# Second attention of a two-layer block: scores computed a second time with keys on partitions, in place of turning the exponentials

**Profiler page.** One profiled execution on the slowest core, in us unless ns is written; L12 is line 12 of the kernel. 1 busy time (PEld: TensorE's weight loads), 2 busy tenths in 40 slices (PEclk: granted clock), 3 DMA queues, 4 the chain that ended last, 5 costly groups with the idle time before them and its releaser, 6 DMA issues.

```text
span 1102.7 us, 17906 instructions
## 1 busy us (share of the span) xinstructions
PE 814.6 (74%) x4768; PEld 611.0 (55%) x4768; DVE 911.6 (83%) x3310; ACT 352.1 (32%) x695; POOL 558.4 (51%) x547
## 2 busy tenths in 40 slices
PE   4686867868777878776877786608744779999987
PEld 2465656647555656565666565408722445656655
DVE  4999999999999999999999999413556667787762
ACT  1121222212221222221222222102213667788731
POOL 3666766766766766667667576053177112020020
PEclk9698887888887888887888888858968799999999
DMA  9100000000000000000000000006311111221001
GB/s 274 52 1 0 0 0 0 0 1 1 1 0 0 0 0 1 1 0 0 0 0 1 1 0 1 1 38 165 86 37 59 61 64 60 78 72 65 0 1 38
DMA packets 31528, 31.96 MB, mean 29 GB/s; under 512 B 3456, under 2 KB 27136, under 8 KB 30336
## 3 DMA queue, kind: packets, MB, share of 16 engines
q1 hardware_dynamic: 29184, 25.20, 7.2%
q0 software_dynamic: 2304, 6.29, 1.9%
HBM read 23.62 MB, written 7.86 MB: 29 GB/s over the span
## 4 chain that ended last, share of the span: by engine, by line
DVE 57%; PE 28%; issue 4%; DMA 4%; POOL 3%; ACT 2%; SPq 1%; DVEq 1%; ACTq 0%; POOLq 0%
DVE top L1152 26%; DVE rest L1163 25%; PE ps L852 6%; PE ps L882 6%; PE ps L901 5%; DMA ring<-parts_d 3%; PE ps L1040 2%; PE ps L1049 2%; PE ps L911 1%; POOL dispatched L471 1%; PE ps L802 1%; POOL xn_all L483 1%; PE ps L789 1%; DVE xn_all L1115 1%; ACT s_sb L569 1%
## 5 line engine op out<-in xcount | busy, mean ns | idle before, releaser
L247 POOL TENSOR_SCALAR mask<-s_sb,top,peak 128x256 f32<-128x256 f32 x252 | 304.9, 1223 | 224.0 <-DVE top L1152 209.9
L1152 DVE MAX8 top<-rest 128x8 f32<-128x256 f32 x768 | 267.4, 408 | 0.0
L1163 DVE MATCH_REPLACE8 rest<-top,rest 128x256 f32<-128x256 f32 x512 | 203.2, 406 | 0.0
L569 ACT ACTIVATE s_sb<-ps 128x1024 f32<-128x1024 f32 x64 | 65.6, 1025 | 359.1 <-PE ps L852 314.2
L852 PE MATMUL ps<-qk_all,q_st 128*128 (+1 forms) x512 | 172.0, 495 | 4.4 <-POOL q_st L358 1.2
L866 PE MATMUL ps<-qk_all,k_st 128*128 (+1 forms) x512 | 160.1, 396 | 11.3 <-POOL mask L247 11.2
L869 PEld LDWEIGHTS ps<-neg_ident,mask 128*128 128x128 f32 x1024 | 158.6, 195 | 14.9
L869 PE MATMUL ps<-neg_ident,mask 128*128 128x128 f32 x1024 | 158.3, 278 | 0.0
L852 PEld LDWEIGHTS ps<-qk_all,q_st 128*128 128x128 f32 x512 | 122.1, 251 | 45.5 <-issue 24.6
L911 PE MATMUL ps<-ident,ot_sb 128*128 128x128 f32 x128 | 32.8, 347 | 140.3 <-DVE xn_all L1187 139.8
L901 PE MATMUL ps<-pt_sb,v_st 128*32 128x256 f32 x1024 | 135.2, 387 | 1.3 <-POOL v_st L392 0.5
(11 more groups left out here) (122 smaller groups left out, 1004.2 us busy)
## 6 DMA issues: line engine op xcount, KB each, us to landing
ring<-parts_d SPq DMA_DIRECT2D x24, 192.0 KB
ring<-parts_d SPq DMA_DIRECT2D x8, 576.0 KB
ring<-in_w SPq DMA_DIRECT2D x16, 256.0 KB, 5.5
ring<-in_w POOLq DMA_DIRECT2D x16, 256.0 KB, 3.9
parts_d<-hT SPq DMA_DIRECT2D x48, 64.0 KB, 2.5
dispatched<-zero_rows SPq DMA_DIRECT2D x1, 1280.0 KB, 9.3
xg<-dispatched SPq DMA_DIRECT2D x4, 320.0 KB, 4.9
expert_out<-y_sb SPq DMA_DIRECT2D x16, 80.0 KB, 2.5
```

What stands on the lines that cost most here:

```text
L247: engine.tensor_scalar(mask[:, hp, u, :], s_sb[:, hp, u, :], top[:, hp, u, TOPU - 1:TOPU], peak[:, hp, u:u + 1], ALU.is_lt, ALU.add).then_ ...
L569: nc.scalar.activation(s_sb[:, hp], ps_scores0, ACT.Copy).then_inc(scores_saved, 1)
L1152: nc.vector.max(top[:, hp, u, 8 * r:8 * r + 8], src[:, u, :]).then_inc(tops_done if last else top_step, 1)
L1163: nc.vector.match_replace(rest[:, u, :], top[:, hp, u, 8 * r:8 * r + 8], src[:, u, :], NEG).then_inc(top_step, 1)
```

**Timings so far.**

- time, median of 3 runs: 1103.77 us (1103.54 to 1104.02)
- span of the profiled execution: 1102.7 us
- busy, whole span: TensorE 814.6 us (74%), VectorE 911.6 us (83%), ScalarE 352.1 us (32%), GpSimd 558.4 us (51%)
- busy, 1000 to 1040 us (second attention): TensorE 40.0, VectorE 31.5, ScalarE 32.3, GpSimd 2.0 us
- mean granted TensorE clock: 0.853 of full over the span; 1.00 from 920 to 1060 us

**Task.**

```python
# x: (8, 256, 128); 16 heads of 8; rope turns pairs of q and k
def L1_attn(x):                       # x is layernorm(x)
    q = rope((x @ Wq.T + bq).reshape(B, S, H, D).transpose(0, 2, 1, 3))
    k = rope((x @ Wk.T + bk).reshape(B, S, H, D).transpose(0, 2, 1, 3))
    v =      (x @ Wv.T + bv).reshape(B, S, H, D).transpose(0, 2, 1, 3)
    attn = softmax(einsum('bhqd,bhkd->bhqk', q, k) / sqrt(D))
    out = einsum('bhqk,bhkd->bhqd', attn, v)
    return out.transpose(0, 2, 1, 3).reshape(B, S, E) @ Wo.T + bo
...
x = x + L0_attn(layernorm(x)); x = x + L0_moe(layernorm(x))
x = x + L1_attn(layernorm(x)); x = x + L1_ffn(layernorm(x))
```

**Patch.**

- The scores are computed twice from the same stacks: queries on partitions for the maximum alone, and, two steps later (`LAG = 2`), keys on partitions for the exponentials. Before the second product a matmul with `sel` (minus one, 12 partitions) puts minus the row maximum, split into three bfloat16 parts, into the same PSUM bank.
- GpSimd splits the maxima (`split_peaks`), TensorE turns them (`turn_peaks`), ScalarE copies them (`save_pkT`).
- ScalarE exponentiates one head, 128x512, from PSUM straight into the operand of the value product. The turning of the exponentials and both copies of the turned ones are gone, and the negated maxima on VectorE too.
- The value product of a step is issued as a whole (`sum_values1`: both key tiles, four heads each) in place of two halves.
- The stacks are loaded by step (4 loads, 288 KB together) into 8 slots, in place of by batch into 2. The products read 72 partitions of them in place of 128, so the clearing of the others is left out.

```diff
 # queue of loads
-                    rows = b % 2 * 2 * HEADS
-                    for a in range(PARTS):
-                        sp.dma_start(stack[a * STACK // PARTS:(a + 1) * STACK // PARTS, rows:rows + HEADS, :],
-                                     parts_d[b, 0, a].unsqueeze(0).to_broadcast([PARTS, HD, HEADS * SEQ])).then_inc(stack_in, 16)
...
+                    for g in range(GROUPS):
+                        it = b * GROUPS + g
+                        if it >= SLOTS1:
+                            sp.wait_ge(st_done, JH * (it - SLOTS1 + 1))
+                        if it >= 2:
+                            sp.wait_ge(stack_in[it % 2], 16 * 4 * (it // 2))
+                        row = it % SLOTS1 * JH
+                        ts = slice(g * JH * SEQ, (g + 1) * JH * SEQ)
+                        for a in range(PARTS):
+                            sp.dma_start(stack[a * STACK // PARTS:(a + 1) * STACK // PARTS, row:row + JH, :],
+                                         parts_d[b, 0, a, :, ts].unsqueeze(0).to_broadcast([PARTS, HD, JH * SEQ])).then_inc(stack_in[it % 2], 16)
...
 # GpSimd
+            def split_peaks(h, p):
...
+                nc.gpsimd.tensor_tensor(pk[:, p, 0], peaks, zeros, ALU.add).then_inc(pk_step, 1)
+                pool.wait_ge(pk_step, 3 * it + 1)
+                nc.gpsimd.tensor_tensor(pk_left[:], peaks, pk[:, p, 0], ALU.subtract).then_inc(pk_step, 1)
+                pool.wait_ge(pk_step, 3 * it + 2)
+                nc.gpsimd.tensor_tensor(pk[:, p, 1], pk_left[:], zeros, ALU.add).then_inc(pk_step, 1)
+                pool.wait_ge(pk_step, 3 * it + 3)
+                nc.gpsimd.tensor_tensor(pk[:, p, 2], pk_left[:], pk[:, p, 1], ALU.subtract).then_inc(pk_done, 1)
 # ScalarE
-                for u in range(4):
-                    nc.scalar.activation(e_sb[:, hp, u, :], src[:, u, :], ACT.Exp,
-                                         bias=negm[:, hp, u:u + 1], scale=SCALE).then_inc(exp_done, 1)
+                for j in range(JH):
+                    act.wait_ge(st_done, JH * it + j + 1)
+                    nc.scalar.activation(pt1[p][:, j].rearrange("p a n -> p (a n)"), ps[:, 4 + j % 2, :], ACT.Exp, scale=SCALE)\
+                        .then_inc(pt_done[1], 1)
+            def save_pkT(h, p):
...
+                nc.scalar.activation(pkT[:, p, :], ps_pkT, ACT.Copy).then_inc(pkT_saved, 1)
 # TensorE
+            def scores1(h, p, hp):
...
+                if since(h, p, 1):
+                    pe.wait_ge(max_done, 2 * it + hp - 1)
...
+            def turned_scores(h, p, hp):
+                it = 2 * h + p
+                if hp == 0:
+                    pe.wait_ge(pkT_saved, it + 1)
+                for jj in range(2):
+                    j = 2 * hp + jj
+                    if hp or since(h, p, 1):
+                        pe.wait_ge(pt_done[1], JH * it + j - 1)
+                    q, k = stacked(h, p, j)
+                    nc.tensor.matmul(ps[:, 4 + jj, :].rearrange("p (a n) -> p a n", a=KT), sel[:, j, :],
+                                     pkT[:, p, :].unsqueeze(1).to_broadcast([PEAKS, KT, SEQ]), start=True, stop=False, skip_group_check=True)
+                    for kt in range(KT):
+                        mm = nc.tensor.matmul(ps[:, 4 + jj, kt * SEQ:(kt + 1) * SEQ], k[:, kt * P:(kt + 1) * P], q,
+                                              start=False, stop=(kt == KT - 1), skip_group_check=True)
+                    mm.then_inc(st_done, 1)
+            def turn_peaks(h, p):
+                it = 2 * h + p
+                pe.wait_ge(pk_done, it + 1)
...
+                for qt in range(KT):
+                    mm = nc.tensor.matmul(ps_pkT[:, qt * P:(qt + 1) * P], pk[:, p, :, :, qt].rearrange("p a j -> p (a j)"), ident_b[:],
+                                          start=True, stop=True)
+                mm.then_inc(peaks_T, 1)
+            def sum_values1(h, p):
...
+                for kt in range(KT):
+                    for j in range(JH):
+                        mm = nc.tensor.matmul(ps_o[32 * j:32 * j + 32, :], v_st[:, kt, j, :], pt1[p][:, j, kt, :],
+                                              start=(kt == 0), stop=(kt == KT - 1), skip_group_check=True)
 # one step of TensorE, second attention
+                def step(h, p):
+                    s, k, v, t = back(h, p, LAG), back(h, p, 1), back(h, p, LAG + 1), back(h, p, LAG + 2)
+                    for hp in range(2):
+                        if live(s[0]):
+                            turned_scores(*s, hp)
+                        if live(h):
+                            scores1(h, p, hp)
+                    if live(k[0]):
+                        turn_peaks(*k)
+                    if live(v[0]):
+                        sum_values1(*v)
+                    if live(t[0]):
+                        turn_back(1, 2 * t[0] + t[1])
 # VectorE
-                nc.vector.tensor_scalar(negm[:, hp, :], row_max[:, :, hp], -SCALE, None, ALU.mult).then_inc(neg_done, 1)
-            def save_pt(it, hp):
-                nc.vector.tensor_copy(pt_sb[:, hp, 1].rearrange("p a n -> p (a n)"), ps[:, 5, :]).then_inc(pt_done_v, 1)
...
-            def clear_slot(e):
```

More of the change, by code:

```diff
@@ L43 @@
 STACK = PARTS * PARTS * HD
+SLOTS1 = 8
+PEAKS = PARTS * JH
+LAG = 2
 def build(nc, x, w0, bqk0, bv0, bo0, gate, w1, w2, w5, bqk1, bv1, bo1, ffw1, ffb1, ffw2, ffb2,
-          ident_d, neg_ident_d, hmask_d, cos_d, sin_d, triu_d, rev_d, spill_d, out):
+          ident_d, neg_ident_d, hmask_d, cos_d, sin_d, triu_d, rev_d, spill_d, sel_d, out):
     with ExitStack() as ctx:
@@ L110, in build @@
         neg_ident = sb("neg_ident", [P, P])
-        row_max = sb("row_max", [P, 4, 2])
-        negm = sb("negm", [P, 2, 4])
+        row_max = sb("row_max", [P, 2, 2, 4])
+        pk = sb("pk", [P, 2, PARTS, JH, KT], BF16)
+        pk_left = sb("pk_left", [P, JH, KT])
+        pkT = sb("pkT", [PEAKS, 2, SEQ], BF16)
+        sel = sb("sel", [PEAKS, JH, P], BF16)
+        ident_b = sb("ident_b", [P, P], BF16)
         s_sb = sb("s_sb", [P, 2, 4, SEQ])
@@ L190, in build @@
         ff_done, added = sem("ff_done"), sem("added")
-        part_made, left_made, parts_out, stack_zeroed, stack_in = (sem(n) for n in (
-            "part_made", "left_made", "parts_out", "stack_zeroed", "stack_in"))
+        part_made, left_made, parts_out = (sem(n) for n in ("part_made", "left_made", "parts_out"))
+        stack_in = pair("stack_in")
         stored = sem("stored")
@@ L222, in build, with back, live, since @@
         ps_o = ps[:, 6, 0:SEQ]
+        ps_pkT = ps[0:PEAKS, 6, SEQ:2 * SEQ]
         ps_ctx = ps[:, 7, 0:SEQ]
+        def back(h, p, n):
+            return h + (p - n) // 2, (p - n) % 2
+        def live(h):
+            return not isinstance(h, int) or 0 <= h < ITERS // 2
+        def since(h, p, n):
+            return not isinstance(h, int) or 2 * h + p >= n
         def staggered(a, b):
@@ L314, in _ @@
                     sp.wait_ge(parts_out, 16 * 2 * PARTS * (b + 1))
[L315 to L318, removed]
-                    rows = b % 2 * 2 * HEADS
-                    for a in range(PARTS):
-                        sp.dma_start(stack[a * STACK // PARTS:(a + 1) * STACK // PARTS, rows:rows + HEADS, :],
-                                     parts_d[b, 0, a].unsqueeze(0).to_broadcast([PARTS, HD, HEADS * SEQ])).then_inc(stack_in, 16)
-                    sp.dma_start(stack[0:STACK, rows + HEADS:rows + 2 * HEADS, :],
-                                 parts_d[b, 1].rearrange("a d n -> (a d) n").unsqueeze(0).to_broadcast([PARTS, PARTS * HD, HEADS * SEQ]))\
-                        .then_inc(stack_in, 16)
+                    for g in range(GROUPS):
[9 more added lines that the diff above has]
+                                         parts_d[b, 0, a, :, ts].unsqueeze(0).to_broadcast([PARTS, HD, JH * SEQ])).then_inc(stack_in[it % 2], 16)
+                        row += SLOTS1 * JH
+                        sp.dma_start(stack[0:STACK, row:row + JH, :],
+                                     parts_d[b, 1, :, :, ts].rearrange("a d n -> (a d) n").unsqueeze(0).to_broadcast([PARTS, PARTS * HD, JH * SEQ]))\
+                            .then_inc(stack_in[it % 2], 16)
             with sp.Fori(0, CHUNKS) as c:
@@ L441, in serve0 @@
                 stage_v(0, ITERS - 1)
+            def split_peaks(h, p):
+                it = 2 * h + p
+                if since(h, p, 2):
+                    pool.wait_ge(peaks_T, it - 1)
+                pool.wait_ge(max_done, 2 * it + 2)
+                peaks = row_max[:, p].rearrange("p a u -> p (a u)").rearrange("p (j q) -> p j q", q=KT)
+                zeros = zero_rows[:, 0:JH * KT].rearrange("p (j q) -> p j q", q=KT)
+                nc.gpsimd.tensor_tensor(pk[:, p, 0], peaks, zeros, ALU.add).then_inc(pk_step, 1)
[5 more added lines that the diff above has]
+                nc.gpsimd.tensor_tensor(pk[:, p, 2], pk_left[:], pk[:, p, 1], ALU.subtract).then_inc(pk_done, 1)
             def serve1():
@@ L445, in serve1 @@
```

(237 more changed lines are left out.)

35 lines of the change are left out of this document (16 added, 19 removed).

**Effect.** The edit cost 4.2% of the run time.

The changed kernel takes 1150.51 us (1146.82 to 1152.68, 4 runs) against 1103.89 us (1103.54 to 1105.79): a ratio of 1.0415, 95% interval 1.0393 to 1.0438. It is slower by 46.6 us; the forecast was 32 us faster.

A forecast was written before the change was run, and what follows sets the result against it. TensorE, without long pauses, was taken to bound the second attention: 38 us from shorter steps plus about 10 from an earlier start, less about 10 for lag and 6 for stalls, gains 32: 1072 us, 1055 to 1090 in 8 of 10.

The forecast's parts named there:

- The exchange of turning products for a second score product is nearly even: Second attention, TensorE: turning products of 2.3 us a step go, second scores, peak products and tiny turns of about 2.2 come.
- a step will take 4.9 us in place of 6.1: Second attention: 32 steps fall from 6.1 to 4.9 us each, 38 us in all, including 7.6 us of load waits.
- a slow start: The clock's start in the second attention, counted with GpSimd stalls and address work as about 6 us lost together.
- Address work: Addresses for twice as many stacked operands, counted with GpSimd stalls and the clock's start as about 6 us lost together.
- Sixteen value products in one go cost what eight did: Second attention, TensorE: sixteen value products one behind another take 1.08 us, as eight in the loop; saves about 1 us a step.
- Neither ScalarE nor VectorE will hold TensorE: Second attention: ScalarE drops to 4 exponentials of some 0.60 us, VectorE loses its copies, so neither holds TensorE.
- The stage starts about 10 us earlier because the first load is smaller: Ahead of the second attention: the first stack load is a quarter as large, so the stage starts about 10 us earlier.
- The 10 us set against it for two more steps of lag: Second attention: filling and draining two more steps of lag loses about 10 us.
- The strongest way to a slower kernel: 128 small stack loads deliver one step per 7 us at best: stage 224 us, kernel near 1120; slower overall given 0.09.

**Why the prediction was wrong.**

The main cause of the slowdown is TensorE's clock. The change leaves TensorE mostly products over few partitions: the score products (72) and the peak product (12) fill about 6.0 of the 8.6 us of a slow step (993.83 to 999.82 us). It takes out the turns of the exponentials, which used 128. Though TensorE is busy 169.63 of 170 us between 900 and 1070 us, its granted clock there is 0.64 of full, where the kernel before had 1.00 from 920 to 1060 us. Padding the stacks to 128 partitions with zeros, with the clearing that this needs, brought the clock to 0.99 and the kernel from 1150.5 to 1099.8 us; padding the peak product alone, to 1.00 and 1098.4 us; both, to 1093.5 us. The stacks alone give back 51 us, more than the whole loss of 46.6 us.

Point by point:

- The exchange of turning products for a second score product is nearly even, and a step will take 4.9 us in place of 6.1: this is the step that failed. It priced the new products by rows of the kernel before, taken at full clock, and took that clock for granted; the clock entered only as a slow start, within 6 us for the whole stage. The step took 7.47 us.
- Even at full clock the step was mis-sized: 5.74 us with both operands on 128 partitions. The term missing was work on TensorE's sequencer, which derives two stack rows from registers for each head, now twice a step. Address work was named, but only as a part of those 6 us. With the loop written out, so that all addresses and counts waited for are constants, quiet steps fell to 4.45 us and the kernel from 1093.5 to 1076.6 us. That this is within 4.6 us of the forecast 1072 is partly luck: the quiet step is shorter than forecast, and waits for the loads of the stacks bring the mean step back to 5.23 us.
- So the forecast missed by 78.5 us: padding both operands gave back 57.1 us, the loop written out 16.9 us more, and 4.6 us are left.
- Sixteen value products in one go cost what eight did: right at full clock (1.07 us), and was lost to half clock inside the stage (1.93 us).
- Neither ScalarE nor VectorE will hold TensorE: nearly right. With both operands on 128 partitions the first peak product of a step waits some 0.26 us for ScalarE's copy of the turned maxima.
- The stage starts about 10 us earlier because the first load is smaller: the first score product came 7.1 us earlier. About right. The 10 us set against it for two more steps of lag were not measured by themselves.
- The strongest way to a slower kernel is that the many small loads cannot be delivered in time: this was the wrong rival. In the changed kernel no such load holds up a step once the first two have come; it became a wait (9.9 us in 100) only once the quiet steps were down to 4.45 us.

What was wrong was not the score products' 72 partitions by themselves. Taking 72 in place of 128 in the kernel before changed nothing (1105.84 us, ratio 0.9998, clock 1.00), probably because its turns were still there. In the changed kernel 128 partitions in either of two kinds of product, the stacks or the peak product, were enough to hold the clock. The value products, on 128 partitions by 32 columns in every step, did not hold it up. How much of a step must be tall was not tried.

By the Trainium skill, "TensorE: Matmul & The Clock Gate", section "The HAM clock gate", the clock follows how busy the engine has been, and pauses close it. The trace does not agree with that alone: the changed kernel shows 0.37 us of pause in 170 us and a clock of 0.64, the same kernel with padded stacks 5.97 us in 120 us and 0.99. A long pause did lower the clock here too: with both operands padded and the loop written out, the clock was 0.50 from 996 to 998 us, behind 3.99 us of waiting for a load, and a peak product took 0.63 in place of 0.38 us.

**What to carry to other kernels.**

When a change swaps tall products (many partitions) for low ones on TensorE, read the granted clock of the stage before pricing the new products, and ask which product keeps it up. If the clock falls on a busy engine, try the operands on all 128 partitions with zeros below: it cost a clearing ahead of the stage here and gave back 51 us. When products get small and each takes its address from a loop variable, look at the weight loads' idle time put down to "issue" and price it per operand, not per stage.

**What the runs showed of the hardware.**

- Zeros count: 56 rows of zeros in the stacks, or 116 in the peak product, add nothing to the result, and lifted the granted clock from 0.64 (900 to 1070 us) to 0.99 and 1.00 (900 to 1020 us).
- The effect does not add up product by product. At 72 and 12 partitions the clock swung between its two levels (1.2 and 2.4 GHz) within a step, with next to no pause in the profile; with either the stacks or the peak product at 128 it stayed up.
- With a peak product of 12 partitions beside score products of 72 or 128, a head took 0.64 us at full clock, with addresses from registers and with constant ones alike. With both on 128 it took 0.52 us, and 0.44 us with constant addresses.
